# Storing a node table in pieces during the folds, picking items inside layer 0, and giving clamped items their own copies of the last row

## The diff under test

The store of the table is cut into eight pieces of bins, in the order in which set two completes them. In the sort, DVE counts for each piece how many of set two's tiles lie before its end, and turns that into a count of half bodies; ACT reads the counts and issues each piece when the folds have come that far. In layer 1 it does so once the input rows are all added, after body 98. The 50 picks of items by alias, which ran after the last fold of layer 0, run one per body under set two's folds. Items at or beyond the last node get a row number in the table's last, otherwise unused block, 37504 plus the partition, and SP fills that block with 128 copies of the last node's row after layer 1.

```diff
+COPIES_AT = (BLOCKS - 1) * P
+PIECES = ((129, BINS), (111, 129), (92, 111), (LOW_BINS + 1, 92), (0, 18), (18, 37), (37, 56), (56, LOW_BINS + 1))
...
+        def piece_of(y, k):
+            return slice(PIECES[k][0] * 2, min(PIECES[k][1] * 2, BLOCKS - 1 if y else BLOCKS))
...
@@ sync
             sp.wait_ge(folded[0][3], TURNS)
-            sp.dma_start(h1_v, table_b).then_inc(h1_written, 16)
...
             sp.wait_ge(folded[1][3], TURNS)
-            sp.dma_start(g_v, table_b).then_inc(g_written, 16)
+            last_row = table_b[LAST % P:LAST % P + 1, LAST // P:LAST // P + 1, :]
+            sp.dma_start(g_table[COPIES_AT:COPIES_AT + P, :].rearrange("(o r) d -> o r d", o=1),
+                         last_row.to_broadcast([1, P, DIM])).then_inc(g_written, 16)
...
@@ gpsimd
-                            pool.wait_ge(h1_written, 16)
+                            pool.wait_ge(h1_written, 16 * len(PIECES))
...
-                        pool.wait_ge(g_written, 16)
+                        pool.wait_ge(g_written, 16 * (len(PIECES) + 1))
...
@@ scalar
+            act.wait_ge(turns_counted, 3)
+            turns_of = [act.value_load(turns_done[0:1, k:k + 1], min_val=SET_BODIES[0] * 2, max_val=TURNS)
+                        for k in range(len(PIECES) - 1)] + [TURNS]
+            def store_pieces(y, stored_in, stored):
+                for k, turns in enumerate(turns_of):
+                    act.wait_ge(folded[y][3], turns)
+                    blocks = piece_of(y, k)
+                    act.dma_start(stored_in[:, blocks, :], table_b[:, blocks, :]).then_inc(stored, 16)
+            store_pieces(0, h1_v, h1_written)
...
+            act.wait_ge(emb_added, EMB_TURNS)
+            store_pieces(1, g_v, g_written)
             act.wait_ge(folded[1][3], TURNS)
...
@@ vector
+            def count_ends():
+                first_keys = sorted_of(keys[1][last_keys], 1)[0:1]
+                for k in range(len(PIECES) - 1):
+                    if k:
+                        dve.wait_ge(ends_counted, k)
+                    dve.tensor_scalar(by_block(before_end), first_keys, end_of(k), None, ALU.is_lt).then_inc(ends_marked, 1)
+                    yield
+                    dve.wait_ge(ends_marked, k + 1)
+                    dve.tensor_reduce(tiles_done[:, k:k + 1], before_end, AX.X, ALU.add).then_inc(ends_counted, 1)
+                    yield
+                dve.wait_ge(ends_counted, len(PIECES) - 1)
+                dve.tensor_scalar(turns_done[:, :], tiles_done[:, :], 15.0, None, ALU.add).then_inc(turns_counted, 1)
+                dve.wait_ge(turns_counted, 1)
+                dve.tensor_scalar(turns_done[:, :], turns_done[:, :], 4, None, ALU.logical_shift_right).then_inc(turns_counted, 1)
+                dve.wait_ge(turns_counted, 2)
+                dve.tensor_scalar(turns_done[:, :], turns_done[:, :], float(SET_BODIES[0] * 2), None, ALU.add
+                                  ).then_inc(turns_counted, 1)
+                yield
...
                 if z:
                     yield from split_places(z)
                     dve.wait_ge(places_made[z], 1)
+                    yield from count_ends()
...
+            done(dve.tensor_scalar(part_xf[:, 0:1], part_f[:, :], float(COPIES_AT - LAST), None, ALU.add))
+            done(dve.tensor_scalar(match, items_f, float(LAST), part_xf[:, 0:1], ALU.is_ge, ALU.mult))
+            done(dve.tensor_tensor(items_f, items_f, match, ALU.add))
...
+            with dve.Fori(SET_BODIES[0], SET_BODIES[0] + LENGTH) as i:
+                fold_all(0, i)
+                pick(i - SET_BODIES[0])
+            with dve.Fori(SET_BODIES[0] + LENGTH, BODIES - 1) as i:
+                fold_all(0, i)
...
-            dve.wait_ge(h1_written, 16)
+            dve.wait_ge(h1_written, 16 * len(PIECES))
```

More of the change, by code:

```diff
@@ L1 @@
+import struct
 from contextlib import ExitStack
@@ L28 @@
 TABLE_WORDS = BLOCKS * DIM
+LAST = N_NODES - 1
+COPIES_AT = (BLOCKS - 1) * P
+assert LAST < COPIES_AT
 EDGE_COLS = -(-N_EDGES // P)
@@ L228, in bass_graph_session_scores @@
         val_plane = [plane(vals[1][1], 0, F32), plane(keys[1][last_keys], 1, F32)]
+        before_end = plane(vals[1][1 - last_vals], 1, F32)[0:1]
         near_int = [plane(keys[z][1 - last_keys], z) for z in range(SETS)]
@@ L321, in bass_graph_session_scores @@
         tiny = sb("tiny", [P, 8], F32)
+        tiles_done = sb("tiles_done", [1, len(PIECES) - 1], F32)
+        turns_done = sb("turns_done", [1, len(PIECES) - 1], I32)
         banks = ctx.enter_context(nc.psum_tensor("banks", [P, 8, 512], F32))
@@ L371, in bass_graph_session_scores @@
         records_saved = [sem(f"records_saved{z}") for z in range(SETS)]
+        ends_marked = sem("ends_marked")
+        ends_counted = sem("ends_counted")
+        turns_counted = sem("turns_counted")
         rest_zeroed = sem("rest_zeroed")
@@ L417, in bass_graph_session_scores, with end_of @@
         stored = [sem(f"stored{k}") for k in range(SCORE_SLOTS)]
+        def piece_of(y, k):
+            return slice(PIECES[k][0] * 2, min(PIECES[k][1] * 2, BLOCKS - 1 if y else BLOCKS))
+        def end_of(k):
+            low, high = PIECES[k]
+            bits = (low + 128 - LOW_BINS + 1) * 2 ** BIN_SHIFT - 1 if low >= LOW_BINS else (high + 1) * 2 ** BIN_SHIFT
+            return struct.unpack("<f", struct.pack("<I", bits))[0]
         HEADS, RESTS = 16 * (PLANES + 1), 16 * PLANES
@@ L471, in _ @@
             sp.wait_ge(records_saved[1], RESTS)
-            with sp.Fori(SET_BODIES[0], BODIES) as i:
-                load_edges(0, i)
             sp.dma_start(items_i.rearrange("p (g l) -> p g l", l=LENGTH),
@@ L478, in _ @@
                          alias.rearrange("(g p) l -> p g l", p=P)).then_inc(items_loaded, 16)
+            with sp.Fori(SET_BODIES[0], BODIES) as i:
+                load_edges(0, i)
             sp.wait_ge(folded[0][3], TURNS)
-            sp.dma_start(h1_v, table_b).then_inc(h1_written, 16)
             @each_turn(sp, EMB_TURNS)
@@ L899, in _ @@
             act.activation(row_scale, row_scale, ACT.Sqrt).then_inc(rooted, 1)
-            act.wait_ge(g_written, 16)
+            act.wait_ge(g_written, 16 * (len(PIECES) + 1))
             @each_turn(act, NORM_CHUNKS // 2)
@@ L1293, in _ @@
                     fold(0, i, q, True, sort_between)
[L1294 to L1297, removed]
             dve.wait_ge(items_loaded, 32)
@@ L1304, in _ @@
             done(dve.tensor_scalar(items_f, items_f, 0.0, float(N_NODES - 1), ALU.max, ALU.min))
-            done(dve.memset(picked, 0.0))
+            done(dve.tensor_scalar(part_xf[:, 0:1], part_f[:, :], float(COPIES_AT - LAST), None, ALU.add))
+            done(dve.tensor_scalar(match, items_f, float(LAST), part_xf[:, 0:1], ALU.is_ge, ALU.mult))
+            done(dve.tensor_tensor(items_f, items_f, match, ALU.add))
+            dve.memset(picked, 0.0).then_inc(pick_step, 1)
             items_g = items_f.rearrange("p (g l) -> p g l", l=LENGTH)
@@ L1308, in _, with pick @@
             match_g = match.rearrange("p (g l) -> p g l", l=LENGTH)
-            @each_turn(dve, LENGTH)
-            def _(j):
-                wait_past(dve, pick_step, j * 2)
+            def pick(j):
+                dve.wait_ge(pick_step, j * 2 + 1)
                 dve.scalar_tensor_tensor(
@@ L1315, in _ @@
                     op0=ALU.is_equal, op1=ALU.mult).then_inc(pick_step, 1)
-                dve.wait_ge(pick_step, j * 2 + 1)
+                dve.wait_ge(pick_step, j * 2 + 2)
                 dve.tensor_tensor(picked, picked, match, ALU.add).then_inc(pick_step, 1)
-            dve.wait_ge(pick_step, 2 * LENGTH)
+            with dve.Fori(SET_BODIES[0], SET_BODIES[0] + LENGTH) as i:
[3 more added lines that the diff above has]
+                fold_all(0, i)
+            for q in range(BODY_GROUPS):
+                fold(0, BODIES - 1, q, q < BODY_GROUPS - 2, nothing)
+            dve.wait_ge(pick_step, 2 * LENGTH + 1)
             dve.memset(picked_i[:, S:S + 2 * LENGTH], 0).then_inc(items_picked, 1)
             dve.tensor_copy(picked_i[:, 0:S], picked).then_inc(items_picked, 1)
-            dve.wait_ge(h1_written, 16)
+            dve.wait_ge(h1_written, 16 * len(PIECES))
             dve.wait_ge(items_picked, 2)
```

## The program it belongs to

```python
h = emb; acc = emb                       # emb [37501, 128]
for _ in range(2):                       # rows, cols, vals: 450000 edges
    h = segment_sum(vals[:, None] * h[cols], rows, 37501)
    acc = acc + h
g = acc / 3
hidden = g[items]                        # items [1024, 50]; indices beyond the end are clamped
seq = take_along_axis(hidden, alias[:, :, None], axis=1)
q = seq.sum(1) @ Wq.T + bq;  k = seq @ Wk.T + bk;  v = seq @ Wv.T + bv
w = softmax(einsum("bd,bld->bl", q, k) / sqrt(128))
select = 12 * normalize(einsum("bl,bld->bd", w, v))
scores = select @ normalize(g).T         # [1024, 37501]
# of the 50 columns of items, 45 are drawn up to some 300000 and 5 up to some 37400
```

## Where the time went without the edit

| what | us |
|---|---|
| time, median of 3 runs | 11939.9 (11938.62 to 11941.83) |
| profiled execution: its own time / its span | 11911.91 / 11910.1 |
| PE busy | 6493.5 (55%) |
| DVE busy | 7822.0 (66%) |
| ACT busy | 1290.2 (11%) |
| POOL busy | 7657.7 (64%) |
| chain that ended last: POOL gathers of both layers (L538) | 39% |
| the same chain: issue / PE / DMA / DVE | 20% / 15% / 14% / 10% |

### Profiler output for the unedited kernel

The page is one execution under the profiler, slowest core; times in us unless marked ns, Lnnn a source line. Parts: engine busy times, 40 slices in busy tenths (PEclk is TensorE's granted clock), DMA queues, the critical chain, the costliest instruction groups (busy, mean ns, idle before and its releaser), DMA issues.

```text
span 11910.1 us, 127526 instructions
## 1 busy us (share of the span) xinstructions
PE 6493.5 (55%) x33706; PEld 5660.0 (48%) x33706; DVE 7822.0 (66%) x18015; ACT 1290.2 (11%) x1188; POOL 7657.7 (64%) x8024
## 2 busy tenths in 40 slices
PE   3012555556555555555455555555555555554667
PEld 3012555555555555555445555555555555552333
DVE  9999999988995555555555555555555555555433
ACT  2433222222220000000000000000000000003223
POOL 0002777777777777777667777777777777774342
PEclk9855777777777777777777777777777777776888
DMA  0000222222222222222322222222222222226887
GB/s 19 0 0 26 54 55 54 53 53 53 54 62 54 54 54 54 54 53 54 90 75 58 59 58 59 58 59 58 58 59 58 59 58 55 54 54 114 182 172 209
DMA packets 801633, 763.19 MB, mean 64 GB/s; under 512 B 520739, under 2 KB 634020, under 8 KB 801190
## 3 DMA queue, kind: packets, MB, share of 16 engines
q0 software_dynamic: 256512, 525.85, 20.0%
q1 hardware_dynamic: 543202, 229.23, 6.8%
q10 hardware_dynamic: 1732, 5.87, 0.1%
HBM read 562.34 MB, written 198.00 MB: 64 GB/s over the span
## 4 chain that ended last, share of the span: by engine, by line
POOL 39%; issue 20%; PE 15%; DMA 14%; DVE 10%; SPq 1%; ACT 1%; POOLq 0%; DVEq 0%; ACTq 0%
POOL room L538 39%; PE banks L639 12%; DMA room<-h_table,edges 5%; DMA room<-in_emb,edges 5%; DMA out_scores<-room 4%; PE banks L718 2%; DVE table L1136 2%; DVE table L1133 2%; DVE table L1167 1%; DVE table L1170 1%; DVE table L1155 1%; SPq L460 1%; DVE room L1406 1%; DVE room L1408 1%; PE banks L581 0%
## 5 line engine op out<-in xcount | busy, mean ns | idle before, releaser
L639 PE MATMUL banks<-room 128*128 128x128 f32 x30464 | 5526.0, 356 | 4164.2 <-DMA room<-h_table,edges 2089.6
L639 PEld LDWEIGHTS banks<-room 128*128 128x128 f32 x30464 | 5093.2, 261 | 4596.5 <-DMA room<-in_emb,edges 1995.4
L1259 DVE TENSOR_TENSOR table<-table,banks 128x256 f32 x7616 | 3138.4, 412 | 3377.7 <-PE banks L639 3350.9
L538 POOL DMA_INDIRECT room<-in_emb,edges x3808 | 3637.4, 955 | 2264.1 <-DMA tile_place<-tile_places 1103.9
L538 POOL DMA_INDIRECT room<-h_table,edges x3808 | 3620.8, 951 | 1234.8 <-issue 1045.8
L1234 DVE TENSOR_SCALAR room<-row_f,edges 128x256 f32<-128x256 f32 x7616 | 3160.4, 415 | 3.4 <-DMA tile_place<-tile_places 3.3
L561 POOL DMA_INDIRECT room<-g_table,room x400 | 398.3, 996 | 603.2 <-PE banks L700 408.6
L718 PE MATMUL banks<-table,room 128*128 (+1 forms) x1184 | 627.3, 683 | 275.8 <-ACT room L933 226.8
L896 ACT ACTIVATE room<-table 128x896 f32 (+1 forms) x42 | 39.8, 949 | 4791.4 <-DVE table L1259 4782.9
L718 PEld LDWEIGHTS banks<-table,room 128*128 128x128 f32 x1184 | 245.3, 217 | 616.4 <-issue 577.7
L602 PE MATMUL banks<-ident,table 128*128 128x128 f32 x208 | 48.3, 421 | 779.3 <-DVE table L1139 772.6
(11 more groups left out here) (182 smaller groups left out, 2770.6 us busy)
## 6 DMA issues: line engine op xcount, KB each, us to landing
out_scores<-room SPq DMA_DIRECT2D x288, 512.0 KB, 2.7
room<-in_emb,edges POOLq DMA_INDIRECT x3808
room<-h_table,edges POOLq DMA_INDIRECT x3808, 2.5
h_table<-table SPq DMA_DIRECT2D x1, 18816.0 KB, 67.9
room<-in_emb SPq DMA_DIRECT2D x98, 192.0 KB, 2.6
g_table<-table SPq DMA_DIRECT2D x1, 18816.0 KB, 67.9
edges<-sorted_edges SPq DMA_DIRECT2D x952, 12.0 KB
tile_place<-tile_places SPq DMA_DIRECT2D x952, 0.0 KB
```

Source lines behind the costliest of these rows:

```text
L538: pool.indirect_dma_start(rows[:, q % 4 * QUARTER + t, :], None, source, bass.IndirectOffsetOnAxis(edges[q // 2][:, at:at + 1], 0),).then_ ...
L639: last = pe.matmul(product_ps(q, t)[:, h * DIM:(h + 1) * DIM], places[:, (q % 2) * QUARTER + t, h * P:(h + 1) * P], rows[:, q % 4 * QUARTE ...
L1259: dve.tensor_tensor(into, into, product_ps(q, t), ALU.add).then_inc(folds[y] if t < QUARTER - 1 else folded[y][q % 4], 1)
```

## Expected

The prediction took the layers to be bound by GpSimd issuing one gather per 1.25 us, and the change to act at their ends and in the scoring. Sum: 11940 - 57 - 30 - 273 + 35 = 11615 us, range 11535 to 11740.

## Measured

The kernel now needs 3.1% less time.

The changed kernel takes 11575.27 us (median of 4 runs, 11573.55 to 11576.27); the kernel before took 11940.84 us beside it (median of 4 runs, 11938.62 to 11941.83). The ratio is 0.9694, with a 95% interval of 0.9677 to 0.9711: 365.6 us less.

A forecast was written before the change was run, and what follows sets the result against it.

The forecast's parts named there:

- The shared row: Scoring: most descriptors of a gather read one row; scattered copies cut a group from 129 to 90 us, gaining 273 us.
- The end of layer 0: GpSimd's 74.67 us wait during whole store and picks shrinks to the last piece, some 11 us with issue: 57 us off.
- The end of layer 1: Of GpSimd's 75.42 us wait about 57 go, but normalizing the table becomes the limit: 30 us off.
- The costs: Fourteen early pieces sharing DMA engines with the gathers, and counting the ends on VectorE in the sort: 35 us added.
- The rival of the prediction: Stores, not the shared row, slow scoring gathers; 14 pieces each stall gathers 9 us: 11980 us; slower given 0.03.

## Review

### Why the prediction was right

The prediction was 11615 us with a range of 11535 to 11740, and the time is 11575.27 us. The main cause of the measured gain is the spreading of one shared row over 128 copies, which speeds the gathers of the scoring: put alone into the kernel before it gave 276.2 us (11919.86 to 11643.65 us, timed side by side), and with everything else of the change kept but all clamped items reading one copy the kernel took 11850.81 us, 69.1 us under the same kernel before.

**The shared row (forecast -273 us, in the profiles -273.2 us).** The prediction read it from one window of the scoring: with 41 gathers in 65 us the DMA engines were full at 112 GB/s, and nearly four fifths of the indices are clamped to one row, so it took the repeats and not the bytes to be the limit. It priced a gather of scattered rows by the layers, at 0.28 us of the 16 engines. Measured, a gather of the scoring cost 1.24 us before and 0.26 us after, at the same packets and bytes, and its landing fell from 14.0 to 3.3 us; with one shared copy in the new place it was 1.21 us and 12.9 us. A group cycle, from the first gather that one group's attention releases to the first that the next one's does, fell from 767.0 / 6 = 127.8 us to 524.9 / 6 = 87.5 us. The forecast was 90 us: 56 us for 40 gathers at 1.25 us and their landing, 31 us of attention, and a little for the stores. In the cycle shown the sum after the last landing starts 54.2 us after the first gather, and the next gathers come 33.9 us after that, so both terms held. That the total fits to 0.2 us is luck: the forecast took seven cycles of 39 us, and the profiles show six of 40.4 us and 31.1 us in what follows them.

**The faster gathers did not run into another limit.** In a cycle of 88 us PE is busy for 74 us and the DMA engines for 69%. The same 210 matmuls took 86.93 us of PE before, at a mean granted clock of 0.82 of full speed, and 74.23 us after, at 0.92; with one shared copy they took 84.49 us at 0.84. So PE's own time shrank with the cycle and did not set its length; what raised the clock no run isolates.

**The end of layer 0 (forecast -57 us, measured -58.3 us).** The prediction left only the table's last piece to be stored there and put the picks under the folds. From the last fold to the first gather it was 68.8 us and is 10.5 us; the last piece, 2432 KB, lands in about 10 us. This needed both moves: with the table stored whole again the gap was 68.8 us as before (11654.15 us in all), and with the picks back behind the last fold the gap stayed at 10.6 us, but POOL waited 43.90 us a little later, and 50 of the 58 us were lost again in layer 1 (11616.18 us).

**The end of layer 1 (forecast -30 us, measured -28.1 us).** The gathers start after 18.64 us of waiting instead of 75.42, 56.8 us sooner. As forecast, the normalizing of the table then ends last: VectorE works at it from 10730.75 us, right behind the last fold, to 10834.6 us, and the attention of the first group begins behind it, at 10835.74 us:

```profile
10730.75 2.08 DVE L1411 TENSOR_REDUCE room<-room 128x7 f32<-128x896 f32 x2 [1.43 <-ACT room L932]
...
10788.23 46.38 DVE L1426 TENSOR_TENSOR room<-table,room 128x896 f32 x39 [0.39 <-PE banks L695]
10835.74 2.31 DVE L1454 TENSOR_REDUCE room<-room 128x128 f32<-128x1280 f32 x1 [1.13 <-PE banks L695]
```

**The costs (forecast +35 us, measured +21.3 us) were the mis-sized term.** The prediction put them down to the stores of the early pieces beside the gathers and to the counting of the pieces' ends. In layer 1, with a burst of five pieces in it, there is no cost: the layer took 4788.2 us before and 4786.3 us after, and POOL waited for nothing once the layer's gathers ran (at most 0.32 us between two of them). The cost sits in layer 0, whose last fold ends 23.2 us later, and it is the counting and the picks on VectorE, not the pieces: POOL's busy time for the same 3808 gathers rose from 3637.4 to 3659.3 us, by 21.9 us. The counting's seven compares each fell beside a gather of 1.93 to 2.29 us instead of 0.94, some 7 us together. Behind the counting, in the same 2235 us of layer 0, POOL got through this many gathers in the kernel before, with picks and pieces (the changed kernel), with the picks alone (table stored whole), and with the pieces but no picks (picks back behind the last fold); the windows show POOL's busy time (gathers), clock, DMA share and GB/s:

```profile
3665.00:5900.00 2235.00, 1691.04 (x1785) 0.77 0.22 54
...
3665.00:5900.00 2235.00, 1694.49 (x1775) 0.77 0.25 61
...
3665.00:5900.00 2235.00, 1694.28 (x1775) 0.76 0.22 53
...
3665.00:5900.00 2235.00, 1692.25 (x1782) 0.77 0.25 61
```

At 1.25 us a gather the picks cost some 12 us, which the prediction had put at nothing because VectorE has slack under the folds, and the pieces nothing beside the picks and at most some 4 us by themselves. The last fold agrees within a few us: it came 11.9 us later than before with the picks alone, 16.4 us later with counting and pieces but no picks.

The sum of the forecast was -325 us, that of the profiles is -338.3 us: 13.3 us more, nearly all of it from the costs. The other 27.3 us up to the timed 365.6 us is the time by which the profiled execution of the kernel before was shorter against its timed runs than that of the changed kernel; no trace holds it.

**The rival of the prediction** (the score stores, not the shared row, slow the gathers, and every piece stalls them) falls on both counts: the stores moved 19.20 MB in a cycle of 128 to 129 us as in one of 88 us, and fourteen pieces cost at most a few us, not 9 us each.

### What to carry to other kernels

Look at GB/s beside the DMA share: where the engines are full at a rate well under that of other stretches, something other than the bytes holds them, and here it was indices clamped to one row, so clamped or padded indices are a suspect to test; a copy of that row for each partition, in rows that are free anyway, costs one small store. Where a gap between two phases is filled by two things of equal length, here a store of 68 us and picks of 70 us, removing one alone shows little (here 0 and some 8 us), so price the gap by the longest that remains. A large store can be cut up and put under work that has DMA time free; here it cost hardly more than the counting of when each part is complete.

### What the runs showed of the hardware

**A repeated source row is slow by itself.** In this kernel gathers of 128 rows of 512 bytes, of which by the reference some 79% are the same row, cost 1.21 to 1.24 us of all 16 DMA engines each; with the repeats spread over 128 neighbouring rows 0.26 us. The runs do not show where in the path to the row the time goes.

**VectorE lengthens GpSimd's gather instructions.** A gather normally keeps POOL busy for 0.94 us. In the changed kernel's timeline one that begins beside a pick takes 1.34 us, and one that begins beside the counting's compare on a single partition takes 1.98 us:

```profile
4199.58 0.62 DVE L1365 SCALAR_TENSOR_TENSOR room<-room,row_f 128x400 f32<-128x400 f32 x1
4199.69 1.34 POOL L559 DMA_INDIRECT room<-in_emb,edges  x1 [0.30 <-issue]
4200.24 0.57 DVE L1370 TENSOR_TENSOR room<-room 128x400 f32<-128x400 f32 x1
4201.33 0.95 POOL L559 DMA_INDIRECT room<-in_emb,edges  x1 [0.30 <-issue]
```

```profile
3554.76 1.98 POOL L559 DMA_INDIRECT room<-in_emb,edges  x1 [0.30 <-issue]
3554.91 1.70 DVE L1229 TENSOR_SCALAR room<-room 1x1792 f32<-1x1792 f32 x1
```

From 3665 us to the end of layer 0, 32 of the gathers took over 1.2 us; 31 of them ran beside a pick. With the picks behind the last fold it was 1 gather, in the kernel before none, and with the picks but no pieces 36. So an instruction that fits into VectorE's idle time is not free where GpSimd's issue sets the pace. The Trainium skill, "GPSIMD Engine Reference", section "Specifications", says that GpSimd shares its interfaces to the on-chip memory with VectorE, and that VectorE instructions with two inputs there, or in a two-port mode, contend with it. The first four rows agree, as both instructions of a pick read two such inputs and the gather beside them took 0.40 us more; whether the compare ran in such a mode no run here shows.

**A burst of stores beside gathers can be free.** Five pieces of 2176 to 2432 KB that became ready together in layer 1 moved the layer's length by less than 2 us. Two windows of layer 1's gathers in the changed kernel (POOL's busy time and gathers, clock, DMA share, GB/s), one over the burst and one without it, hold the same number of gathers, though the DMA engines are busy for 86% and 25%:

```profile
9885.00:9945.00 60.00, 45.67 (x48) 0.78 0.86 249
9700.00:9760.00 60.00, 45.52 (x48) 0.84 0.25 57
```
